# Gate logits with the tokens stationary, casts of the weights reordered, guesses of the next batches moved up

## The edit

The gate's matmuls take the tokens as the stationary operand and the 16 gate columns as the moving one, so the logits come out by token and the copy and the two transposes are gone. GpSimd casts the high part of expert 2 as well. ScalarE's casts are cut into `weight_hi` and `weight_neg` and put in another order around `xt_hi_of(0)`; the copy of `b2` goes behind step 3. For batches 2 and 3 `guesses` stands at expert 5 in place of 7, `middle_guess` at 7 in place of 0 of the next batch, the count and `drop_above` at 0 in place of 1, `top2`, `combine` and `drop_eight` at 1 in place of 2.

```diff
-POOL_HI = 2
+POOL_HI = 3
 # TensorE, gate(b)
-                for n, (v, k) in enumerate((v, k) for v in (xt_hi, xt_lo) for k in range(CH)):
-                    last = nc.tensor.matmul(LOGITS_T, gate_parts[:, k].rearrange("p j e -> p (j e)"),
-                                            v[:, b % 2, k, :], start=n == 0, stop=n == 2 * CH - 1)
-                last.then_inc(logits_t_ready, 1)
-            def turn_logits(b):
...
+                for t in range(TILES):
+                    for n, (v, k) in enumerate((v, k) for v in (xt_hi, xt_lo) for k in range(CH)):
+                        last = nc.tensor.matmul(LOGIT_PARTS[:, t].rearrange("p j e -> p (j e)"),
+                                                v[:, b % 2, k, t * P:(t + 1) * P],
+                                                gate_parts[:, k].rearrange("p j e -> p (j e)"),
+                                                start=n == 0, stop=n == 2 * CH - 1)
                 last.then_inc(logits_ready, 1)
 # ScalarE
             sigmoid(0)
-            weight_hi(POOL_HI)
+            weight_neg(2)
+            weight_hi(3)
+            weight_neg(3)
             for b in range(1, BATCHES):
                 sim_copy(b)
             nc.scalar.activation(gate_parts[:, :, 0], gate_sb, ACT.Copy).then_inc(gate_hi_ready, 1)
-            weight_hi(POOL_HI + 1)
             spread_of(1)
-            act.wait_ge(b2_in, 16)
-            nc.scalar.activation(b2_hi[:], b2_sb[:], ACT.Copy).then_inc(b2_hi_ready, 1)
-            weight_hi(POOL_HI + 2)
-            weight_hi(POOL_HI + 3)
+            weight_hi(4)
+            weight_neg(4)
             signs_of(1)
             xt_hi_of(0)
             signs_again_of(1)
+            weight_hi(5)
             for s in range(STEPS):
...
                 gelu(s)
-                if e == 0:
-                    act.wait_ge(logits_t_ready, b + 1)
-                    nc.scalar.activation(logits_t[:], LOGITS_T, ACT.Copy).then_inc(logits_t_copied, 1)
                 hidden_hi(s)
-                if e == 0 and more and b:
-                    signs_again_of(b + 1)
-                if e == (2 if b else 1):
+                if e == 1:
                     act.wait_ge(gap_ready, b + 1)
                     nc.scalar.activation(gap_th[:], gap[:], ACT.Tanh, scale=0.5).then_inc(gap_th_ready, 1)
-                if POOL_HI + 4 + s < EXPERTS:
-                    weight_hi(POOL_HI + 4 + s)
+                if s < 3:
+                    weight_neg(5 + s)
+                if s < 2:
+                    weight_hi(6 + s)
+                if s == 3:
+                    act.wait_ge(b2_in, 16)
+                    nc.scalar.activation(b2_hi[:], b2_sb[:], ACT.Copy).then_inc(b2_hi_ready, 1)
...
-                if e == 5 and b + 2 < BATCHES:
+                if e == 4 and b + 2 < BATCHES:
                     spread_of(b + 2)
+                if e == 6 and b + 2 < BATCHES:
+                    signs_of(b + 2)
                 if e == 7 and b + 2 < BATCHES:
-                    signs_of(b + 2)
+                    signs_again_of(b + 2)
 # GpSimd
             weight_hi(1)
+            weight_hi(2)
             base(0)
             weight_lo(1, 0)
+            weight_rest(2)
             (low part of gate_parts)
-            weight_rest(2)
+            weight_rest(3)
             pool.wait_ge(masked, TILES)
             weight_lo(0, 1)
-            weight_rest(3)
             rstd(veps2, rstd2, 0, ln2_veps, ln2_rstd)
             weight_rest(4)
             pool.wait_ge(xn_ready, TILES)
             weight_lo(1, 1)
-            weight_rest(5)
...                                # in the loop: weight_rest(5 + s) behind hidden_lo(s) for s = 0, 1, 2
 # VectorE, in the loop
-                if more and b and e == 0:
-                    for t in range(TILES):
-                        middle_guess(nxt, t)
-                if more and e == (1 if b else 0):
+                if more and e == 0:
                     (better_guess, count_above, flag_few, drop_above)
-                if b < BATCHES and e == (2 if b else 0):
-                    top2(b)
+                if s == 0:
+                    top2(0)
                 if more and e == 1:
                     take_eight(0)
                 if s == 1:
                     combine(0)
+                if more and e == 1:
                     drop_eight(0)
-                if b and b < BATCHES and e == 2:
+                if 0 < b < BATCHES and e == 1:
+                    top2(b)
                     combine(b)
-                if more and b and e == 2:
-                    drop_eight(0)
...
+                if e == 5 and nxt + 1 < BATCHES:
+                    guesses(nxt + 1)
...
+                if e == 7 and nxt + 1 < BATCHES:
+                    for t in range(TILES):
+                        middle_guess(nxt + 1, t)
                 if more and e == 7:
                     xt_lo_of(nxt)
-                if e == EXPERTS - 1 and nxt + 1 < BATCHES:
-                    guesses(nxt + 1)
+                if e == 7 and nxt + 1 < BATCHES:
                     ln1(nxt + 1)
```

More of the change, by code:

```diff
@@ L162, in xattn_moe_program @@
         logits = sb("logits", [P, TILES, EXPERTS])
-        logits_t = sb("logits_t", [2 * EXPERTS, N])
         best = sb("best", [P, TILES, 8])
@@ L257, in xattn_moe_program @@
         gate_lo_ready = sem("gate_lo_ready")
-        logits_t_ready = sem("logits_t_ready")
-        logits_t_copied = sem("logits_t_copied")
         logits_ready = sem("logits_ready")
@@ L287, in xattn_moe_program @@
         COMB_T = p_g[0:PARTS * EXPERTS, 0:N]
-        LOGITS_T = p_g[0:2 * EXPERTS, 0:N]
         LOGIT_PARTS = p_g[:, N:N + TILES * 2 * EXPERTS].rearrange("p (t j e) -> p t j e", t=TILES, j=2)
@@ L401, in gate @@
                     pe.wait_ge(comb_parts_ready, b)
-                for n, (v, k) in enumerate((v, k) for v in (xt_hi, xt_lo) for k in range(CH)):
-                    last = nc.tensor.matmul(LOGITS_T, gate_parts[:, k].rearrange("p j e -> p (j e)"),
-                                            v[:, b % 2, k, :], start=n == 0, stop=n == 2 * CH - 1)
-                last.then_inc(logits_t_ready, 1)
-            def turn_logits(b):
-                pe.wait_ge(logits_t_copied, b + 1)
-                for t in range(TILES):
-                    last = nc.tensor.transpose(LOGIT_PARTS[:, t].rearrange("p j e -> p (j e)"),
-                                               logits_t[:, t * P:(t + 1) * P],
-                                               ident_sb[0:2 * EXPERTS, 0:2 * EXPERTS])
+                for t in range(TILES):
+                    for n, (v, k) in enumerate((v, k) for v in (xt_hi, xt_lo) for k in range(CH)):
[3 more added lines that the diff above has]
+                                                start=n == 0, stop=n == 2 * CH - 1)
                 last.then_inc(logits_ready, 1)
@@ L438, in up @@
                 if b == 0:
-                    if e < POOL_HI:
+                    if e < 2:
                         pe.wait_ge(w_lo_ready[e][0], 1)
@@ L461, in down @@
                 b, e = divmod(s, EXPERTS)
-                if b == 0 and e < POOL_HI:
+                if b == 0 and e < 2:
                     pe.wait_ge(w_lo_ready[e][1], 1)
@@ L496, in _ @@
                         gate(b)
-                    if e == (2 if b else 1):
-                        turn_logits(b)
                     if e == 5:
@@ L557, in weight_hi, with weight_neg @@
                 nc.scalar.activation(w_hi[:, e], w_sb[:, e], ACT.Copy).then_inc(w_hi_ready, 1)
-                act.wait_ge(w_hi_ready, e - POOL_HI + 1)
+            def weight_neg(e):
+                if e < POOL_HI:
+                    act.wait_ge(w_hi_early, e + 1)
+                else:
+                    act.wait_ge(w_hi_ready, e - POOL_HI + 1)
                 nc.scalar.activation(w_lo[:, e], w_hi[:, e], ACT.Copy, scale=-1.0).then_inc(w_neg_ready, 1)
@@ L661, in weight_rest @@
             def weight_rest(e):
-                pool.wait_ge(w_neg_ready, e - POOL_HI + 1)
+                pool.wait_ge(w_neg_ready, e - 1)
                 nc.gpsimd.dma_start(w_lo[:, e], w[:, e].bitcast(F32R), accum_op=ALU.add).then_inc(w_rest_in[e], 16)
@@ L720, in _ @@
                     rstd(veps1, rstd1, 1, ln1_veps, ln1_rstd)
-                    weight_rest(6)
-                if s == 1:
-                    weight_rest(7)
+                if s < 3:
+                    weight_rest(5 + s)
                 if more and b and e == 0:
```

## What the kernel has to compute

```python
x = x + xattn(ctx_512, layernorm(x), Wq, Wk, gamma)      # 4 batches of 256 tokens, 256 features
x = x + ffn(layernorm(x), ...)
...
# xattn: sim = Q K^T (256x256 per batch); keep each row's 76 largest, A = sigmoid(sim)*mask,
#        A = (A + A^T)/2; result (1-gamma)*adj + gamma*A
# ffn, for all 8 experts:
probs = softmax(x @ gate_w); gate_score, gate_idx = top_k(probs, 2)   # gate_w: 256 x 8
combine = einsum(gate_score / sum, onehot(gate_idx)) * alpha
h = gelu(einsum('th,ehi->eti', x, fc1_w) + fc1_b)
y = einsum('eti,eih->eth', h, fc2_w) + fc2_b
out = einsum('eth,te->th', y, combine)
```

## Where the time went without the edit

| what | value |
|---|---|
| time, median of 3 runs | 135.93 (135.66 to 136.01) |
| the profiled execution | 135.68, its span 133.9 |
| busy: TensorE, VectorE, ScalarE, GpSimd | 120.3, 96.1, 89.5, 64.4 |
| chain of waits, share of the span | PE 56%, DVE 21%, ACT 16%, issue 4% |
| 0 to 29: TensorE busy | 9.99 of 13.00, then 11.22 of 16.00 |
| 29 to 42: TensorE busy, granted clock | 12.83 of 13.00, at 0.91 |
| 55 to 68: TensorE, VectorE busy | 11.76, 12.30 of 13.00 |
| 81 to 94: TensorE, VectorE busy | 11.76, 12.62 of 13.00 |

### Profiler output for the unedited kernel

The page is one execution under the profiler, slowest core; times in us unless marked ns, Lnnn a source line. Parts: engine busy times, 40 slices in busy tenths (PEclk is TensorE's granted clock), DMA queues, the critical chain, the costliest instruction groups (busy, mean ns, idle before and its releaser), DMA issues.

```text
span 133.9 us, 2763 instructions
## 1 busy us (share of the span) xinstructions
PE 120.3 (90%) x904; PEld 110.1 (82%) x904; DVE 96.1 (72%) x399; ACT 89.5 (67%) x213; POOL 64.4 (48%) x65
## 2 busy tenths in 40 slices
PE   6796985289999999999699999996999999999990
PEld 3443753279998999999599999995999999999990
DVE  0068897193799489999987699999787436933472
ACT  3188999959999849866388498645954644446510
POOL 2047658715763974543059535330793335453300
PEclk9999999968999999999999999999999999999999
DMA  2999948995396000002000000020000002000002
GB/s 64 250 389 417 410 164 133 198 197 105 47 149 120 5 0 0 2 5 78 0 2 0 2 5 2 0 78 2 5 0 0 5 0 78 0 0 5 2 0 78
DMA packets 3380, 10.05 MB, mean 75 GB/s; under 512 B 396, under 2 KB 868, under 8 KB 3364
## 3 DMA queue, kind: packets, MB, share of 16 engines
q1 hardware_dynamic: 2500, 6.71, 13.8%
q0 software_dynamic: 864, 3.15, 13.6%
HBM read 8.81 MB, written 1.05 MB: 74 GB/s over the span
## 4 chain that ended last, share of the span: by engine, by line
PE 56%; DVE 21%; ACT 16%; issue 4%; DVEq 0%; ACTq 0%
PE p_y L477 23%; PE p_h L455 22%; DVE acc L1052 5%; ACT w_hi L557 4%; ACT w_lo L559 3%; DVE left L871 3%; ACT h_act L574 2%; DVE above L833 2%; PE p_y L355 2%; PE p_g L339 1%; ACT h_hi L582 1%; DVE picked L1009 1%; PE p_y L339 1%; DVE left L882 1%; PE p_g L403 1%
## 5 line engine op out<-in xcount | busy, mean ns | idle before, releaser
L688 POOL TENSOR_TENSOR h_lo<-h_act,h_hi 128x512 fp32r<-128x512 f32 x31 | 40.5, 1309 | 48.1 <-ACT h_hi L582 33.3
L574 ACT ACTIVATE h_act<-p_h,small_sb 128x256 f32<-128x256 f32 x64 | 26.7, 469 | 19.3 <-PE p_h L455 18.4
L455 PE MATMUL p_h<-xt_hi,w_hi 128*128 128x256 f32 x128 | 33.7, 286 | 2.9 <-ACT xt_hi L566 2.7
L455 PE MATMUL p_h<-xt_hi,w_lo 128*128 128x256 f32 x128 | 33.3, 282 | 0.0
L1052 DVE SCALAR_TENSOR_TENSOR acc<-p_y,comb,acc 128x256 f32<-128x256 f32 x55 | 24.0, 476 | 11.0 <-PE p_y L477 10.2
L477 PE MATMUL p_y<-w_hi,h_hi 128*128 128x256 f32 x126 | 26.1, 288 | 2.5 <-DVE acc L1052 2.5
L455 PEld LDWEIGHTS p_h<-xt_hi,w_hi 128*128 128x128 f32 x128 | 24.6, 193 | 3.4 <-issue 3.3
L455 PE MATMUL p_h<-xt_lo,w_hi 128*128 128x256 f32 x128 | 26.0, 284 | 0.0
L477 PE MATMUL p_y<-w_hi,h_lo 128*128 128x256 f32 x126 | 25.0, 280 | 0.0
L477 PE MATMUL p_y<-w_lo,h_hi 128*128 128x256 f32 x126 | 25.0, 280 | 0.0
L455 PEld LDWEIGHTS p_h<-xt_hi,w_lo 128*128 128x128 f32 x128 | 24.7, 193 | 0.0
(11 more groups left out here) (141 smaller groups left out, 184.6 us busy)
## 6 DMA issues: line engine op xcount, KB each, us to landing
w_sb<-w SPq DMA_DIRECT2D x8, 512.0 KB, 7.9
w_lo<-w POOLq DMA_DIRECT2D x6, 512.0 KB, 5.7
x_sb<-x SPq DMA_DIRECT2D x1, 768.0 KB, 8.2
out<-acc SPq DMA_DIRECT2D x3, 256.0 KB, 2.5
x_sb<-x SPq DMA_DIRECT2D x1, 256.0 KB, 4.1
out<-acc SPq DMA_DIRECT2D x2, 128.0 KB, 2.0
attn_sb<-attn SPq DMA_DIRECT2D x1, 192.0 KB, 4.7
small_sb<-small SPq DMA_DIRECT2D x1, 97.5 KB, 4.3
```

Source lines behind the costliest of these rows:

```text
L455: last = nc.tensor.matmul(dst, w_[:, e, 0, k, c * P:(c + 1) * P], v[:, b % 2, k, :], start=n == 0, stop=n == len(trio) - 1)
L574: last = nc.scalar.activation(h_act[:, s % 2, c], tiled(p_h[s % 2])[:, c, :], ACT.Gelu, bias=b1_sb[:, e, c:c + 1])
L688: nc.gpsimd.tensor_tensor(h_lo[:, s % (LAG + 1)], h_act[:, s % 2], h_hi[:, s % (LAG + 1)], ALU.subtract).then_inc(h_lo_ready, 1)
```

## Timing with the edit

New time over old: 0.9857, so faster.

The changed kernel took 133.78 us (133.65 to 134.02, 4 runs) against 135.8 (135.38 to 136.01, 4 runs) of the kernel before: a ratio of 0.9857, 95% interval 0.9828 to 0.9886, so 2.0 us faster. Its profiled execution has a span of 132.0, where the one before had 133.9.

A forecast was written before the change was run, and what follows sets the result against it. ScalarE was taken as the pace until `up(5)` starts, TensorE from there, with VectorE late at the turns to batches 1 and 2. Sum: 135.93 - 2.3 (start) + 0.1 (gate), turns net 0, = 133.7 us, range 131.8 to 135.1.

The forecast's parts named there:

- Start: ScalarE's list up to `up(5)` of batch 0: rows taken near 24.3, `up(5)` about 2.3 us earlier.
- Gate: Eight small matmuls, 0.8, replace four of 0.46 and two transposes of about 0.2: nothing to +0.5 over four batches, +0.1 taken.
- Turns: To batches 1 and 2: VectorE's work one step earlier, each TensorE wait of 1.2 becomes 1.0 to 2.0, net 0.
- the hope that the slow operation wouldn't recur: At the turns on VectorE: each wait less than 1.0 to 2.0 if one slow operation doesn't recur.

## Looking back

### Why the prediction came out right, with three terms off

133.7 was forecast and 133.78 measured. The direction and the cause were right. That the size fits so well is luck: the sum was -2.3 for the start, +0.1 for the gate of the experts and nothing for the turns from one batch to the next; measured were -3.4, +0.7 and +0.9, and the errors nearly cancelled.

**The main cause: ScalarE's list up to the sixth `up` of batch 0, `up(5)`, became shorter and lost its idle time.** With the casts reordered and one of them moved to GpSimd, and nothing else of the change, the kernel took 132.17 us against 135.58: 3.4 faster, more than the whole change brings. In the trace of that kernel `up(5)` starts at 38.80 in place of 41.87. The parts of these 3.1, from the two timelines of ScalarE: 1.08 for the cast that GpSimd took, 0.30 for the copy of `b2` that went behind, about 0.36 because three casts and their negatives no longer stand next to each other (a cast with its own negative behind it takes 1.07 to 1.10, with anything else behind it 0.95), 0.29 of an idle gap ahead of the last copies of similarities, and 1.59 of idle time ahead of the first GELU, less 0.74 of new idle time ahead of the transposed rows (the normalised tokens that every `up` needs). That makes 2.9.

**Start: forecast -2.3, measured -3.4.** In the changed kernel `up(5)` starts 3.18 earlier, 0.9 more than forecast, in two halves. The forecast had ScalarE take the rows near 24.3; it takes them at 23.87, 2.87 earlier than before in place of 2.4. And it put two more casts behind the rows at +2.1: the four casts there took 4.08, the six of the changed kernel take 5.70, so 1.62 more, because each then takes 0.95. From the rows to `up(5)` it is 0.31 less than before in place of 0.1 more. The start at TensorE's full clock was not in the sum by name, only as part of the idle time ahead of the GELU. The rest, up to 3.4, comes behind `up(5)` and from the spread of the runs: the profiled executions differ by 3.2.

**The clock is part of it, not all.** Before, TensorE stood 2.7 us for the rows and was then granted the lower of its two levels (0.50, 1.2 GHz) for about 3 us, so the first `up` took 2.68. Keeping it busy with 21 more spare products in the unchanged kernel won 0.9 us by itself (134.66 against 135.58). Putting the cast of expert 2 back on ScalarE, in the kernel with only the start changed (132.17), gave 133.23 and 133.38 in the two executions with a mean granted clock of 1.000, so it cost 1.1, the length of the cast; in the two others, 134.10 and 134.28, the lower clock cost 0.9 more. In the one of these that was traced the rows came 0.8 later, TensorE stood 2.0, the granted clock from 24 to 28 was 0.57 and the first `up` took 2.37.

**Order for its own sake is worth little.** With both casts of expert 5 put back ahead of the rows, the rows came 1.13 later but the time was only 0.4 longer (132.57 against 132.17): ScalarE does the same work either way, and only its idle time counts; TensorE's wait was 1.2 there and the granted clock stayed at 1.00.

**Gate: forecast +0.1, measured +0.7** (132.89 with the new gate on top of the start, 132.17 without; 0.5 between their profiled executions). Eight small matmuls took 0.79 in place of four in 0.46, as forecast. The step that failed was to set the two saved transposes against that. With the turns as before, the pace at the turns to batches 1 and 2 goes gate, `down`, addition, and on through some 11 us of VectorE's work, so the 0.33 is paid in full, and the saved transposes lay in TensorE's wait: from expert 5 of one batch to expert 5 of the next it takes 26.43 in place of 26.10, twice. In batch 3, where nothing waits, the new gate is 0.09 cheaper.

**Turns: forecast 0, measured +0.9.** The forecast gave 1.0 to 2.0 for each wait in place of 1.2, or less if one slow operation didn't recur, and took no net change. With the moves at the turns taken out the kernel took 132.89 against 133.78, and TensorE's waits for additions were 2.9 in all against 3.9, the longest 1.4 against 2.0. That the search's second half, `top2` and `combine` now crowd into one step of TensorE is the likely reason, but it was not tested apart. The work moved ahead into the steps before may share in it, since the chain lies on VectorE from 45.67 on in the changed kernel and from 52.38 on with the moves taken out. The gate of the first turn falls inside that longer stretch, so the split of the 1.6 into gate and moves holds only for moves that are added last; they were not run without the new gate.

The slow operation did recur, as another one: before, `left` (the search's mask of what is left of a row) took 1.47 in place of 0.42, after, `weight` (the sum of the two gate scores) 1.22 in place of 0.17. That is about 1.05 at each turn in both kernels, so it is not what the moves cost, but what could be won. Each began while GpSimd was in its 1.3 us pass on `h` and ended when that had ended. With reductions of one operand in place of `weight` and the multiplication behind it (and the factor alpha left out) the changed kernel took 131.10, 2.7 less, 2.2 of it from this operation at the two turns. The Trainium skill says in "SBUF — State Buffer", section "Who interferes with whom", that a VectorE instruction with two inputs in SBUF contends with a GpSimd instruction that reads SBUF, that the order of issue decides which of them is blocked, and that `tensor_reduce` on this chip never contends. The trace agrees: `weight` began 0.09 behind the pass and took 1.22; the three reductions, which began 0.10 behind it, took 0.38. This also tells where the hope that the slow operation wouldn't recur went wrong: GpSimd makes such a pass in every step, 1.3 of 2.8 us, so moving the work only changed which two-operand operation met it.

### What to carry to other kernels

Split a change of several parts in the trace by milestones that both kernels share: here it showed at once that one part won more than the whole, and runs with parts taken out then gave 3.4 us for it and 1.6 given back by the two others. On an engine that sets the pace with a fixed list of work, count what it does and where it idles up to the hand-over, not when one item comes; and keep TensorE busy over a wait of 2 to 3 us at the start if nothing else fills it. A saving on an engine that waits anyway is worth nothing while a cost in front of the pacing engine is paid in full, and in a stretch that VectorE paces, keep operations with two SBUF operands away from GpSimd's passes or give them another form.

### What the runs showed of the hardware

- A ScalarE cast of 128x1024 that is followed by an operation on its own result takes 1.07 to 1.10 from start to start, 0.95 to 0.97 with another operation that has nothing to wait for behind it: waiting for the engine's own result costs about 0.12.
- VectorE's two-operand operations were held until a GpSimd two-operand pass had ended (1.22 in place of 0.17, 1.47 in place of 0.42), reductions of one operand were not (0.38 for three), nor was an addition with its other operand in PSUM (0.88 for two banks, as elsewhere). The order of issue was GpSimd first in each case.
- A wait of TensorE of 2.7 us ahead of the first `up` (and one of 1.4 ahead of the transposes before it) was followed by about 3 us at a granted clock of 0.50, one of 1.2 was not; spare products in the gap kept it at 1.00. A wait of 2.0 ahead of the transposes was followed by the lower level in the execution that was traced; two of that kernel's four executions kept a mean granted clock of 1.000.
- Eight fp32r matmuls with 128 columns to load and 16 to stream took 0.79, about 0.1 each, hardly less than the 0.118 each of those of an `up`, with 256 columns to stream (12 in 1.41).
